# The identity products of idle TensorE taken out of the load, the norms, the group norm and the feed-forward layers of a twelve-stage network on eight cores

**Profiler page.** How to read it: one execution, slowest core, us unless ns; L and a number is a source line. 1 busy time by engine, 2 the same in 40 slices (tenths; PEclk the granted TensorE clock), 3 DMA queues, 4 the chain that set the end, 5 groups by cost and what they waited for, 6 DMA issues and landing times. The chain is left out here.

```text
span 1375.3 us, 21019 instructions; the slowest of 8 cores (1356.6 to 1375.3 us)
## 1 busy us (share of the span) xinstructions
PE 1186.0 (86%) x7513; PEld 963.3 (70%) x7513; DVE 925.7 (67%) x1845; ACT 699.7 (51%) x1362; POOL 438.2 (32%) x408
## 2 busy tenths in 40 slices
PE   7798899987888999898399999689889969999776
PEld 6466688854566887676277777667667658888775
DVE  3454788778867887688455455568787955555478
ACT  3204566568985665664232322266578743433354
POOL 0111244213213541264343343127366620000053
PEclk9789999997999999999599999889999989999968
DMA  1103510020036000341100000033213020000030
GB/s 44 47 2 86 174 66 0 1 92 2 2 99 183 27 1 1 92 124 34 69 1 2 1 1 1 2 92 123 74 51 124 1 98 1 1 2 1 1 125 5
DMA packets 35480, 63.76 MB, mean 46 GB/s; under 512 B 6792, under 2 KB 17288, under 8 KB 35120
## 3 DMA queue, kind: packets, MB, share of 16 engines
q1 hardware_dynamic: 35376, 62.42, 14.3%
HBM read 62.11 MB, written 0.29 MB: 45 GB/s over the span
## 5 line engine op out<-in xcount | busy, mean ns | idle before, releaser
L1439 PE MATMUL banks<-moe_a_xn_high,moe_a_w_up_high 128*128 128x512 f32 x256 | 103.5, 404 | 9.5 <-DVE moe_a_combT L627 4.3
L1441 PE MATMUL banks<-moe_a_xn_high,moe_a_w_up_low 128*128 128x512 f32 x256 | 102.9, 402 | 0.0
L1440 PE MATMUL banks<-moe_a_xn_low,moe_a_w_up_high 128*128 128x512 f32 x256 | 102.7, 401 | 0.0
L1053 ACT ACTIVATE moe_a_silu<-banks 128x512 f32<-128x512 f32 x96 | 57.4, 598 | 75.0 <-PE banks L1441 74.7
L1053 ACT ACTIVATE moe_b_silu<-banks 128x512 f32<-128x512 f32 x96 | 57.4, 598 | 73.5 <-PE banks L1441 73.0
L1073 DVE TENSOR_TENSOR moe_a_full<-moe_a_silu,banks 128x512 f32<-128x512 f32 x96 | 65.7, 685 | 41.0 <-ACT moe_a_silu L1053 37.6
L1073 DVE TENSOR_TENSOR moe_b_full<-moe_b_silu,banks 128x512 f32<-128x512 f32 x96 | 65.7, 685 | 39.0 <-ACT moe_b_silu L1053 36.0
L1077 DVE TENSOR_TENSOR moe_a_hidden_low<-moe_a_full,moe_a_hidden_high 128x512 fp32r<-128x512 f32 x96 | 86.1, 897 | 0.2 <-ACT moe_a_hidden_high L1060 0.2
L1077 DVE TENSOR_TENSOR moe_b_hidden_low<-moe_b_full,moe_b_hidden_high 128x512 fp32r<-128x512 f32 x96 | 85.2, 888 | 0.2 <-ACT moe_b_hidden_high L1060 0.2
L1439 PE MATMUL banks<-moe_b_xn_high,moe_b_w_up_high 128*128 128x512 f32 x192 | 78.2, 407 | 7.8 <-DVE moe_b_combT L627 4.4
L1439 PE MATMUL banks<-moe_a_hidden_high,moe_a_w_down_high 128*128 128x512 f32 x160 | 66.4, 415 | 18.3 <-DVE moe_a_hidden_low L824 8.4
(11 more groups left out here) (533 smaller groups left out, 3344.3 us busy)
## 6 DMA issues: line engine op xcount, KB each, us to landing
moe_a_weight<-weights_by_expert SPq DMA_DIRECT2D x24, 512.0 KB, 9.9
moe_b_weight<-weights_by_expert SPq DMA_DIRECT2D x16, 512.0 KB, 9.3
moe_a_raw_up<-in_moe_up SPq DMA_DIRECT2D x2, 1024.0 KB, 11.8
moe_a_raw_down<-in_moe_down SPq DMA_DIRECT2D x2, 1024.0 KB, 13.6
window_slope<-in_win_slope SPq DMA_DIRECT2D x1, 2048.0 KB, 9.5
moe_b_raw_up<-in_moe_up SPq DMA_DIRECT2D x2, 1024.0 KB, 10.8
moe_b_raw_down<-in_moe_down SPq DMA_DIRECT2D x2, 1024.0 KB, 12.8
moe_a_raw_up<-in_moe_up SPq DMA_DIRECT2D x3, 512.0 KB, 8.4
```

The source lines that it names most:

```text
L1053: act.activation(silu[:, k % 2, :], up_slot(k, 0), ACT.Silu).then_inc(silu_done, 1)
L1439: pe.matmul(out, w_high, x_high, start=first, stop=False)
L1440: pe.matmul(out, w_high, x_low, start=False, stop=False)
L1441: return pe.matmul(out, w_low, x_high, start=False, stop=last)
```

**Old kernel.**

- time, median of 3: 1374.51 us (1372.36 to 1375.93)
- profiled execution: 1377.05 us, span 1375.3 us on core 3
- spans of the 8 cores: 1356.6 to 1375.3 us
- PE busy: 1186.0 us (86%), 7513 instructions
- PE weight loads busy: 963.3 us (70%)
- DVE busy: 925.7 us (67%)
- ACT busy: 699.7 us (51%)
- mean granted clock, core 3: 0.929

**Reference program.**

```python
x = x + 0.5 * ffn(layernorm(x))            # relu(x @ W1 + b1) @ W2 + b2, 512 wide
x = x + retention(layernorm(x))            # decayed linear attention, group norm of y, @ W_o
x = x + 0.5 * ffn(layernorm(x))
x = x + 0.5 * moe1(layernorm(x))           # 8 gated experts, top 2
x = x + window_attention(layernorm(x))
x = x + 0.5 * moe1(layernorm(x))
x = x + 0.5 * moe2(layernorm(x))
x = x + gated_attention(layernorm(x))
x = x + 0.5 * moe2(layernorm(x))
x = x + 0.5 * choice_moe(layernorm(x))     # experts choose their tokens
x = x + feature_attention(layernorm(x))
x = x + 0.5 * choice_moe(layernorm(x))
```

**Change tried.** All calls of `keep_busy`, and the function, are taken out, with the waits that only they needed. The turns and their waits for the normalised tiles stay.

```diff
-def keep_busy(pe, chip, times):
-    for _ in range(times):
-        pe.matmul(chip.psum[:, 7, 3 * P:4 * P], chip.ident[:, :], chip.ident[:, :], start=True, stop=True)
 def load_stage(chip):
-        @block.tensor
-        def _(pe):
-            pe.wait_ge(ident_loaded, 16)
-            keep_busy(pe, chip, 4)
 def norm_stage(...):
-            if not attended:
-                keep_busy(pe, chip, 4)
-            pe.wait_ge(moments_done, 1)
-            keep_busy(pe, chip, 3)
             for t in range(TILES):
-                if t % 2 == 0:
-                    pe.wait_ge(affine_ready, t // 2 + 1)
-                    keep_busy(pe, chip, (3, 3, 2, 1)[t // 2])
                 pe.wait_ge(odd_ready if t % 2 else even_ready, t // 2 + 1)
                 turn = nc_t(pe, pair_of(t // 2)[:, t % 2 * P:(t % 2 + 1) * P], xn[:, t, :], chip)
                 if t % 2 == 1:
                     turn.then_inc(xn_turned, 1)
-            keep_busy(pe, chip, 3)
 def normalise_stage(...):
-            keep_busy(pe, chip, 2)
-            pe.wait_ge(std_done, 1)
-            keep_busy(pe, chip, 1)
-            pe.wait_ge(affine_ready, 1)
-            keep_busy(pe, chip, 2)
             for t in range(TILES):
...
-            keep_busy(pe, chip, 2)
 def ffn_stage(...):
             downs(1)
-            pe.wait_ge(relu_done, GROUPS * NC)
-            keep_busy(pe, chip, 3)
 def group_norm_stage(...):
-            keep_busy(pe, chip, 1)
             for k, v in enumerate((moments[:, 0:1], off[:, :])):
                 pe.wait_ge(asked, k + 1)
                 pe.matmul(psum[:, 4, k:k + 1], head_mean[:, :], v, start=True, stop=True).then_inc(averaged, 1)
-                keep_busy(pe, chip, 3)
-            pe.wait_ge(std_done, 1)
-            keep_busy(pe, chip, 3)
-            pe.wait_ge(scale_done, 1)
-            keep_busy(pe, chip, 2)
```

**Forecast.** Around the norms short VectorE and ScalarE chains set the time and TensorE only waits; the products touch its clock. 1374.5 + 10 lost in cold-started stages - 3.4 saved in norms gives about 1381 us, range 1371 to 1393 us.

**After the run.** New time over old: 1.0066, so slower.

The kernel after takes 1384.45 us (median of 4) beside 1375.08 us for the kernel before, a ratio of 1.0066 with a 95% interval of 1.0049 to 1.0083. It is slower by about 9 us. One execution of the kernel after (1478.21 us), and many of the experiments further down and of the kernel before beside them, had some cores at a lower mean granted clock than the rest, which widens the intervals of the ratios; so the experiments are read by stage and by the undisturbed cores too, not by their whole time alone.

A forecast was written before the change was run, and what follows sets the result against it.

The forecast's parts named there:

- A cold start costs about 2 us where TensorE is the limit: Stages behind the norms: a half-clock start gives away about half of its busy PE time, 2 us or a little more.
- The half clock had been forecast to last 4 to 5 us of busy TensorE: Stage starts after an idle gap: the clock stays near 0.50 for some 4 to 5 us of busy PE.
- Five stages would lose: Both feed-forwards and the window, gated and feature attention start at half clock without products: 2 us each, 10 us lost.
- the expert stages nothing, as they start cold already: Four expert stages, judged by rows like the last of group 1, are cold before the change and lose nothing.
- Savings of 3.4 us, all in the norms: Twelve norms: 2.4 us from products behind the last turn, about 1 us from trains that hold the first turn.
- The tail of products behind the last turn: End of each norm: products run 0.83 us past the last turn; some 0.2 us come free, 2.4 us over twelve norms.
- a train of products at half clock holds the first turn: Norms with the clock down: a train of 20 takes 4.03 us, may hold the turn 0.5 us; about 1 us in all.

**Why the prediction was right in its direction, and where a step of it failed.**

**The main cause.** Without the identity products TensorE's granted clock is at half (1.2 GHz) when the stages behind the norms begin, where it had been full (2.4 GHz). That costs about 12.9 us in the two feed-forward layers, the window and the feature attention and the six expert stages, against about 3 us saved, and makes the kernel 9.4 us slower (1384.45 for 1375.08 us, ratio 1.0066, 1.0049 to 1.0083). With every wait kept and only the products left out, the profiled execution took 1383.44 us, beside 1383.73 us for that of the changed kernel, and lost the same time in the same stages; the cores that no lower clock disturbed took 1375.3 us on average, beside 1376.7 in the changed kernel and 1365.0 before.

**A cold start costs about 2 us where TensorE is the limit.** Held, slightly high. The two feed-forward layers lost 1.8 and 1.4 us, the window attention 1.1, the feature attention 1.9, each as the median of the eight cores. The 16 first matmuls of the second feed-forward went from 7.11 to 8.62 us, which is about the whole of its loss. The half clock had been forecast to last 4 to 5 us of busy TensorE; it lasted 3.1 us into the second feed-forward and 3.6 us into the window attention (medians). These four losses vanish (-0.6 us in sum) when the products are put back everywhere but ahead of the expert stages. The Trainium skill says in "TensorE: Matmul & The Clock Gate", Part 1 (the HAM clock gate), that the clock of the idle array is the throttled one and that activity releases it. The traces agree for the full products: 0.50 from 288 to 292 us without them, 1.00 with them, over the same stretch of the same norm. They do not for products of one column, which kept TensorE's record just as busy and left the clock at 0.50.

**Five stages would lose, and the expert stages nothing, as they start cold already.** This is the step that failed. One of the five, the gated attention, lost nothing: before as after it spends about 40 of its 236 us at half clock, nearly 30 of them at its start. The expert stages, of which the prediction counted four and the network has six, lost 6.7 us together. It was true that their large matmuls begin at half clock in either kernel (0.80 us before, 0.77 after, for the first of the second expert stage). But ahead of those each expert stage runs its router, 16 small matmuls on the same engine, and these had been warm: 1.92 us behind the products, 3.55 us without them. In the second expert stage the mean of the eight cores went from 1.94 to 3.55 us, and it is so in all six stages except that the fourth and the last had been cold on several cores before (means 2.55 and 3.35).

Whether a slower router counts depends on what follows it. In the second to the fifth expert stage the first large matmul follows right behind, and it comes 3.4 us after the router's start where it had come after 2.05, 1.8, 2.6 and 2.1 us (medians): 5.0 us of the 6.5 that these four stages lost. In the first, TensorE then waits for VectorE anyway, and the stage lost nothing (0.0 us), though its router took 1.6 us longer. No run changed the router alone. That the products ahead of these stages carry the loss was tried: put back there alone, they bring the six stages from +6.7 to +0.9 us; left out there alone, they cost 5.7 there. For the whole kernel they count for less, because the same products had also held up turns: left out there alone they cost the undisturbed cores 3.4 us, and put back there alone they returned 3.5 of 11.7, each known to about 2 us.

**Savings of 3.4 us, all in the norms.** The size was near (3.0 us), the places were partly wrong. The tail of products behind the last turn did come free, 0.26 us by the second expert stage's norm (1.40 us from the last turn to the router before, 1.14 after), but the turns at half clock (0.69 us for 0.44 a pair) and, after the retention, the projection ahead of them (3.75 us for 2.02) took it back: the twelve norms add up to +0.1 us. That a train of products at half clock holds the first turn was right, and it was more than the 0.5 us forecast: in two norms the first turn comes 3.7 us after the norm's first matmul and not 4.75, and 0.6 us of that remains at the end of each; in the norm behind the gated attention it comes 1.1 us sooner, which is the whole of the 1.0 us booked on that stage. The rest was saved where the prediction had not looked. Ahead of the first turn of the kernel a train of 20 matmuls took 4.51 us; without it that turn comes 0.8 us sooner. Behind the group norm's two tiny products stood a train of 16 matmuls, and the next norm's projection had to wait for it; without it the group norm is 1.2 us shorter. Core 4 before, then after:

```profile
95.68 0.38 PE L1687 MATMUL banks<-group_norm_off,retention_head_mean 128*128 128x1 f32 x2
95.93 3.46 PE L105 MATMUL banks<-ident 128*128 128x128 f32 x16
99.69 2.02 PE L171 MATMUL banks<-w_out,y_features 128*128 128x128 f32 x16 [0.30 <-PEq L75]
```

```profile
95.28 0.38 PE L1659 MATMUL banks<-group_norm_off,retention_head_mean 128*128 128x1 f32 x2 [0.83 <-DVE group_norm_off L1669]
98.12 3.75 PE L160 MATMUL banks<-w_out,y_features 128*128 128x128 f32 x16 [2.46 <-DVEq L75]
```

On cores 0 and 3, where this train took 2.03 us at a higher clock, the group norm was as short before as after (4.06 us).

So two errors partly cancelled: the five stages gave 6.2 us where 10 were forecast, and the six expert stages gave 6.7 where nothing was. That the forecast of 1381 us came out only 3.5 us low is in part luck.

**What to carry to other kernels.**

Work of an idle TensorE that nobody reads can pay, and what it is worth stands in the first instructions of the next stage, not in the stage's bulk: look at the granted clock there, with all the small matmuls ahead of the large ones. Such filler pays only where it ends before the next real matmul could start; the same fillers at half clock took 1.7 times as long (2.47 us for 1.48, ten matmuls) and held the real work up, here by 0.6 us in two norms, by 1.1 us in a third and by 1.2 us behind the group norm. Small matmuls that had been warm lose time to a cold start only where the next one does not wait for another engine anyway. When a change moves one engine's clock, compare the traces stage by stage on every core, for the time of the slowest core can carry more noise than the change has size; and check the sum of the stages against the mean span of the undisturbed cores.

**What the runs showed of the hardware.**

Identity products with one column in place of 128, in the same places and with the same weight loads, filled PE's record just as well (4.00 of 4.00 us, twice, in the norm ahead of the window attention) and left the granted clock at 0.50, where the full ones had brought it to 1.00 in the same norm. A busy share of PE on the page is thus no sign of a full clock.

They were also no cheaper: 20 matmuls took 4.26 us, 0.21 us each, beside 4.03 us for 20 full ones at a clock of about 0.6.

In three of the profiled executions two cores of a die that are neighbours in number ran for 118 to 149 us in all at a third clock, 0.81. This is 200 to 280 us in the kernel with the products ahead of the expert stages only, on core 2 (core 3 is alike), then core 1, then core 0:

```profile
200.00:280.00 80.00, 80.00 (x307) 66.48 (x306) 52.12 (x77) 42.08 (x77) 24.48 (x18) 0.81 0.00 1
```

```profile
200.00:280.00 80.00, 74.70 (x331) 60.88 (x329) 63.97 (x94) 45.18 (x82) 26.84 (x19) 0.99 0.02 6
```

```profile
200.00:280.00 80.00, 80.00 (x354) 66.26 (x354) 66.59 (x91) 48.03 (x88) 28.22 (x20) 1.00 0.00 1
```

Core 2 got through 307 matmuls, core 0 through 354. The Trainium skill, in "TensorE: Matmul & The Clock Gate", Part 1 (the HAM clock gate), tells of a peak-current limit of 13/16 of the clock, which is 0.81, for the whole die. The level agrees; the reach doesn't, as cores 0 and 1 of the same die kept 1.00 and 0.99 here.
